# Convolution of the attention output: three TensorE rounds an image, the fourth slice on VectorE

**Profile.** The page is one execution under the profiler, slowest core; times in us unless marked ns, Lnnn a source line. Parts: engine busy times, 40 slices in busy tenths (PEclk is TensorE's granted clock), DMA queues, the critical chain, the costliest instruction groups (busy, mean ns, idle before and its releaser), DMA issues.

```text
span 3058.4 us, 65921 instructions
## 1 busy us (share of the span) xinstructions
PE 2921.1 (96%) x27966; PEld 1604.5 (52%) x27966; DVE 2202.3 (72%) x2692; ACT 1606.1 (53%) x2743; POOL 1790.3 (59%) x845
## 2 busy tenths in 40 slices
PE   5999999999999999999999999999999989999994
PEld 3455555565555555555555555555555553555454
DVE  5788888868778888588888886888777555324554
ACT  3566666656666666366666665666555513131241
POOL 3777777757677777377777776777777720000000
PEclk9999999999999999999999999999999999999997
DMA  3000000000000000000000000000000011000002
GB/s 124 1 1 1 1 1 1 1 1 1 1 1 1 1 1 1 1 1 1 1 1 1 1 1 1 1 1 1 17 12 3 1 20 25 2 2 13 0 1 110
DMA packets 6643, 28.04 MB, mean 9 GB/s; under 512 B 864, under 2 KB 2272, under 8 KB 4320
## 3 DMA queue, kind: packets, MB, share of 16 engines
q1 hardware_dynamic: 6368, 24.00, 2.5%
HBM read 15.61 MB, written 8.39 MB: 8 GB/s over the span
## 4 chain that ended last, share of the span: by engine, by line
PE 93%; DVE 3%; issue 1%; ACT 1%; DMA 0%; POOL 0%; SPq 0%; ACTq 0%; POOLq 0%; DVEq 0%
PE pvo L1590 31%; PE st L1580 29%; PE mx L1559 9%; PE misc L1547 3%; PE mx L1693 3%; PE mx L1857 1%; PE st L1693 1%; PE mx L1818 1%; PE st L1712 1%; PE mx L1712 1%; PE st L1609 1%; DVE arena L940 1%; PE st L1780 1%; PE misc L1600 1%; PE mx L1609 1%
## 5 line engine op out<-in xcount | busy, mean ns | idle before, releaser
L682 ACT ACTIVATE arena<-st 128x512 f32<-128x512 f32 x2048 | 1214.2, 596 | 866.4 <-PE st L1580 847.9
L600 POOL TENSOR_TENSOR arena<-arena 128x1024 f32<-128x1024 f32 x640 | 1511.9, 2362 | 84.9 <-ACT arena L682 39.7
L940 DVE TENSOR_REDUCE arena<-mx 128x1 f32<-128x1024 f32 x1024 | 1200.2, 1214 | 303.0 <-PE mx L1559 294.0
L1590 PE MATMUL pvo<-arena 128*64 128x256 f32 x8192 | 1286.4, 385 | 1.5 <-ACT arena L682 1.4
L1580 PE MATMUL st<-arena 128*64 128x512 bf16 x8192 | 1276.5, 380 | 4.9 <-ACT arena L682 4.1
L1590 PEld LDWEIGHTS pvo<-arena 128*64 128x64 f32 x8192 | 598.5, 137 | 416.7 <-issue 132.9
L1580 PEld LDWEIGHTS st<-arena 128*64 128x64 bf16 x8192 | 508.5, 110 | 357.6 <-issue 34.8
L596 POOL TENSOR_TENSOR arena<-arena 128x1024 f32<-128x1024 f32 x64 | 151.0, 2359 | 584.2 <-ACT arena L682 584.2
L1559 PE MATMUL mx<-arena 64*64 64x512 bf16 x4096 | 323.8, 390 | 12.8 <-DVE arena L940 12.8
L618 POOL IOTA arena<- 128x256 f32 x1 | 0.3, 344 | 364.7 <-DVE X L1258 364.7
L1559 PEld LDWEIGHTS mx<-arena 64*64 64x64 bf16 x4096 | 74.9, 105 | 224.4 <-issue 132.7
(11 more groups left out here) (268 smaller groups left out, 1994.2 us busy)
## 6 DMA issues: line engine op xcount, KB each, us to landing
X<-in_x SPq DMA_DIRECT2D x8, 1024.0 KB, 12.7
out<-X SPq DMA_DIRECT2D x8, 1024.0 KB, 9.2
arena<-in_rel_table SPq DMA_DIRECT2D x8, 364.5 KB, 5.5
arena<-in_w_qkv_t SPq DMA_DIRECT2D x1, 768.0 KB, 11.9
arena<-in_w_t SPq DMA_DIRECT2D x2, 288.0 KB, 3.5
arena<-in_w_t SPq DMA_DIRECT2D x1, 384.0 KB, 3.2
arena<-in_w_t SPq DMA_DIRECT2D x2, 192.0 KB, 3.1
arena<-in_w_proj_t SPq DMA_DIRECT2D x1, 256.0 KB, 12.1
```

Source lines behind the costliest of these rows:

```text
L600: pool.tensor_tensor(acc_pool[:, :, :], acc_pool[:, :, :], prob[:, j % NBUF, :, :], ALU.add).then_inc(pool_sums, 1)
L682: act.activation(prob[:, j % NBUF, c % 2, :], st[:, c % 2, :], ACT.Exp, scale=SCALE0).then_inc(exp_done, 1)
L940: dve.tensor_reduce(part_max[:, u % SUBS, u // SUBS:u // SUBS + 1], mx[u % 2][:, :, :].rearrange("p r n -> p (r n)"), AX.X, ALU.max).then_ ...
L1590: last = pe.matmul(pvo[half * DH:(half + 1) * DH, 0:QB], v_sb[:, c, h * DH:(h + 1) * DH], prob[:, j % NBUF, c % 2, half * QB:(half + 1) * QB],
```

**Timings so far.**

| quantity | value |
|---|---|
| time, median of 3 runs | 3065.34 us (3065.12 to 3066.34) |
| the profiled execution's own time | 3060.17 us |
| its span | 3058.4 us |
| PE (TensorE matmul) busy | 2921.1 us, 96% |
| DVE (VectorE) busy | 2202.3 us, 72% |
| ACT (ScalarE) busy | 1606.1 us, 53% |
| POOL (GpSimd) busy | 1790.3 us, 59% |
| mean granted TensorE clock | 0.986 |

**Task.**

```python
def _dw_sep_conv(x, dw, pw):
    y = jax.lax.conv_general_dilated(x, dw, (1, 1), 'SAME', ..., feature_group_count=x.shape[1])
    return jnp.einsum('bchw,oc->bohw', y, pw)

h = _batchnorm(x, bn1_g, bn1_b)
qkv = _dw_sep_conv(h, qkv_dw, qkv_pw)            # first convolution, unchanged
...                                              # attention with 256 keys gives o
o = _dw_sep_conv(o, out_dw, out_pw)              # second convolution: the change acts on its depthwise part
out = o + x
```

**Change tried.** The second convolution of each image (`n` odd) has three TensorE rounds instead of four. The four blocks of slice 3 of each half are computed by VectorE: one `tensor_scalar` and eight `scalar_tensor_tensor` for each block, two blocks interleaved, into four 128x512 buffers (`side`) of their own. Block 0's last operation writes to `Z` directly. ScalarE moves blocks 3 and 1 (four copies of 32 partitions each) ahead of its copies of round 1, and block 2 (two copies of 64 partitions) ahead of those of round 2, because the partitions of these blocks have to be turned. In rounds 0 and 1 ScalarE also takes the two PSUM blocks that VectorE took, and in round 2 the two engines take two each, as before. The first convolution is left as it was.

```diff
+ROUNDS = CHUNKS - 1
+SIDE = (3, 1, 2, 0)
...
+        side = shared[:, 0:4 * TB].rearrange("p (a n) -> p a n", a=4)
...
+        def rounds(n):
+            return (CHUNKS, ROUNDS)[n % 2]
...
+        def taken_by_dve(n, q, a):
+            return a >= 2 and (n % 2 == 0 or q == ROUNDS - 1)
...
                 def take_conv(n):
 
-                    for q in range(CHUNKS):
-                        for a in range(2):
+                    for q in range(rounds(n)):
+                        for x in ((), (0, 1), (2,))[q] if n % 2 else ():
+                            move_side(n, x, SIDE[x])
+                        for a in range(4):
                             k, half, i, part = combo(q, a)
-                            act.wait_ge(conv_done, convs(n, q, a))
-                            act.activation(Z[:, k, i * TB:(i + 1) * TB], part, ACT.Copy).then_inc(z_by_act, 1)
+                            if not taken_by_dve(n, q, a):
+                                act.wait_ge(conv_done, convs(n, q, a))
+                                act.activation(Z[:, k, i * TB:(i + 1) * TB], part, ACT.Copy).then_inc(z_by_act, 1)
+
+                def move_side(n, x, a):
+                    k, i = a % KT, a // KT * CHUNKS + CHUNKS - 1
+                    act.wait_ge(side_ready, n // 2 * 3 + x + 1)
+                    rows = 2 * QR if a == 2 else QR
+                    for src in range(0, P, rows):
+                        to = (src + a * QR) % P
+                        last = act.activation(Z[to:to + rows, k, i * TB:(i + 1) * TB], side[src:src + rows, x, :], ACT.Copy)
+                        if src + rows < P:
+                            last.then_inc(side_moved, 1)
+                        else:
+                            last.then_inc(z_by_act, 1)
...
+                def side_blocks(n):
+
+                    dve.wait_ge(o_placed, (n // 2 + 1) * NTB * KT + KT)
+                    for x in (0, 2):
+                        for t, (dy, dx) in enumerate(TAPS):
+                            for y in (x, x + 1):
+                                a = SIDE[y]
+                                k, i = a % KT, a // KT * CHUNKS + CHUNKS - 1
+                                src = H[:, k, i * ROWS + dy:(i + 1) * ROWS + dy, dx:dx + IMG]
+                                acc = side[:, y, :].rearrange("p (r c) -> p r c", c=IMG)
+                                w = col("dw2", k * 9 + t)
+                                if t == 0:
+                                    last = dve.tensor_scalar(acc, src, w, None, ALU.mult)
+                                else:
+                                    dve.wait_ge(dve1_chain, chain1[0] - (0 if t == 8 and y > x else 1))
+                                    dst = acc
+                                    if t == 8 and a == 0:
+                                        dst = Z[:, k, i * TB:(i + 1) * TB].rearrange("p (r c) -> p r c", c=IMG)
+                                    last = dve.scalar_tensor_tensor(dst, src, w, acc, ALU.mult, ALU.add)
+                                if t < 8:
+                                    chain1[0] += 1
+                                    last.then_inc(dve1_chain, 1)
+                                elif a > 0:
+                                    last.then_inc(side_ready, 1)
+                                else:
+                                    last.then_inc(z_by_dve, 1)
...
                 def convolve(n):
 
-                    for q in range(CHUNKS):
+                    for q in range(rounds(n)):
...
-                        if n * CHUNKS + q >= 2:
-                            pe.wait_ge(z_by_act, (n * CHUNKS + q - 1) * 2)
-                            pe.wait_ge(z_by_dve, (n * CHUNKS + q - 1) * 2)
+                        if q >= 2:
+                            per_act, per_dve = ((2, 2), (4, 0))[n % 2]
+                            pe.wait_ge(z_by_act, z_act(n) + (q - 1) * per_act)
+                            if per_dve:
+                                pe.wait_ge(z_by_dve, z_dve(n) + (q - 1) * per_dve)
+                        elif n > 0:
+                            pe.wait_ge(z_by_act, z_act(n))
+                            pe.wait_ge(z_by_dve, z_dve(n))
```

More of the change, by code:

```diff
@@ L81 @@
 CHUNKS = NTB // 2
+ROUNDS = CHUNKS - 1
+SIDE = (3, 1, 2, 0)
+Z_ACT, Z_DVE = (2 * CHUNKS, 4 * ROUNDS - 2 + 3), (2 * CHUNKS, 3)
 FILL_ORDER = (0, 1, 3, 4, 5, 2, 6, 7)
@@ L356, in build @@
         zi_ready = sem("zi_ready")
+        side_ready = sem("side_ready")
+        side_moved = sem("side_moved")
         kv_ready = sem("kv_ready")
@@ L453, in combo, with z_act, z_dve @@
             return a % KT, a // KT, a // KT * CHUNKS + q, bank[(1 - q % 2) * 4 + a]
+        def rounds(n):
+            return (CHUNKS, ROUNDS)[n % 2]
         def convs(n, q, a):
-            return (n * CHUNKS + q) * 4 + a + 1
-        def z_ready(n):
-            return (n + 1) * CHUNKS * 2
+            return (n // 2 * (CHUNKS + ROUNDS) + n % 2 * CHUNKS + q) * 4 + a + 1
+        def z_act(n):
+            return n // 2 * sum(Z_ACT) + n % 2 * Z_ACT[0]
+        def z_dve(n):
+            return n // 2 * sum(Z_DVE) + n % 2 * Z_DVE[0]
+        def taken_by_dve(n, q, a):
+            return a >= 2 and (n % 2 == 0 or q == ROUNDS - 1)
         x_t = x.rearrange("b (k p) h w -> b p k (h w)", p=P)
@@ L717, in fill_h @@
                     if b > 0:
-                        act.wait_ge(conv_done, convs(2 * b - 1, CHUNKS - 1, 3))
+                        act.wait_ge(conv_done, convs(2 * b - 1, ROUNDS - 1, 3))
+                        act.wait_ge(z_by_dve, z_dve(2 * b))
+                        act.wait_ge(side_ready, b * 3)
                     for i in FILL_ORDER:
@@ L1112, in fill_h @@
                     if b > 0:
-                        dve.wait_ge(conv_done, convs(2 * b - 1, CHUNKS - 1, 3))
+                        dve.wait_ge(conv_done, convs(2 * b - 1, ROUNDS - 1, 3))
+                        dve.wait_ge(z_by_dve, z_dve(2 * b))
+                        dve.wait_ge(side_ready, b * 3)
                     for i in FILL_ORDER:
@@ L1119, in take_conv @@
                 def take_conv(n):
-                    for q in range(CHUNKS):
[L1122 to L1125, removed]
+                    if n % 2:
+                        side_blocks(n)
+                    for q in range(rounds(n)):
+                        for a in range(4):
+                            if taken_by_dve(n, q, a):
+                                k, half, i, part = combo(q, a)
+                                dve.wait_ge(conv_done, convs(n, q, a))
+                                dve.tensor_copy(Z[:, k, i * TB:(i + 1) * TB], part).then_inc(z_by_dve, 1)
@@ L1127, in downsample @@
                 def downsample(b):
-                    dve.wait_ge(z_by_act, z_ready(2 * b))
-                    dve.wait_ge(z_by_dve, z_ready(2 * b))
+                    dve.wait_ge(z_by_act, z_act(2 * b + 1))
+                    dve.wait_ge(z_by_dve, z_dve(2 * b + 1))
                     if b > 0:
@@ L1699, in queries @@
                 def queries(b):
-                    pe.wait_ge(z_by_act, z_ready(2 * b))
-                    pe.wait_ge(z_by_dve, z_ready(2 * b))
+                    pe.wait_ge(z_by_act, z_act(2 * b + 1))
+                    pe.wait_ge(z_by_dve, z_dve(2 * b + 1))
                     pe.wait_ge(wq1_ready, 2 * KT)
@@ L1772, in pointwise @@
                 def pointwise(b):
-                    pe.wait_ge(z_by_act, z_ready(2 * b + 1))
-                    pe.wait_ge(z_by_dve, z_ready(2 * b + 1))
+                    pe.wait_ge(z_by_act, z_act(2 * b + 2))
+                    pe.wait_ge(z_by_dve, z_dve(2 * b + 2))
                     for i in range(NTB):
```

**Predicted.** TensorE was taken to bound both stretches, each ended by its last round and VectorE's copies. Cutting a round saves 8.85 us an image, with the side work hidden: 3065.3 - 17.7 = 3047.6 us, range 3044 to 3052 us.

**Effect.** Run time went down by 0.6%.

| kernel | median | runs |
|---|---|---|
| before | 3065.23 us (3059.95 to 3066.34) | 4 |
| changed | 3045.90 us (3044.56 to 3047.56) | 4 |

The changed kernel takes 19.3 us less. The ratio is 0.994, with a 95% interval from 0.9929 to 0.9952. The profiled execution took 3047.56 us.

What follows compares the result with a forecast made beforehand.

Steps and rivals of the forecast that it cites:

- TensorE bounds the stretch, and a round is worth 8.85 us: Second convolution of each image: without the fourth round, the pointwise product can start 8.85 us earlier, 17.7 us in all.
- The forecast of 3047.6 us: Whole kernel: 3065.3 - 17.7 = 3047.6 us, range 3044 to 3052 us, chance 0.93 for faster by over 0.2%.
- VectorE needs 24.0 us for the side work: VectorE in each second convolution: four multiplies at 0.47 us and 32 multiply-adds at 0.69 us, 24.0 us.
- The nearest row: VectorE's multiply-adds: each priced at 0.69 us, the profile's time for a two-input operation.
- VectorE is done with it 4 us before the last round's blocks are ready for copying: VectorE's side work runs from about 2601.4 to about 2625.4 us, 4 us before round 2 is ready for copying.
- ScalarE's moves of the side results take at most 0.60 us each: ScalarE between the rounds: ten moves of at most 0.60 us, 6 us, the last ending at about 2626 us.
- The strongest slower case: VectorE's multiply-adds wait out each result at 1.3 us; stretch 6.6 us late per image, 3078.5 us; slower by over 0.2%: 0.03.
- The clock was taken as at or near full in both stretches: TensorE in both second-convolution stretches: clock at or near full, with no time allowed for a slower one.

**Why the prediction was right.**

The main cause is shown. The second convolution of each image lost one of TensorE's four rounds (a round is four 128x512 blocks), and what replaced it on VectorE and ScalarE ends before anyone needs it: VectorE was through with it 5.1 to 6.7 us before TensorE's last round was ready for copying. At full clock the stretch from the convolution's first matmul to the pointwise product's first went from 38.3 us to 29.4 us, at the slower clock from 39.8 us to 31.0 us: 8.8 to 8.9 us an image at equal clock, 17.7 us in two. Two comparisons of the kernels gave 19.3 us and 17.0 us. The side work and the new split of the copies, with all four rounds kept, gave a ratio of 0.9993 (0.9984 to 1.0003): they cost nothing, and whether they gain up to about 3 us stays open. Measured beside that kernel, the one with three rounds and the same side work, but each result waited out, took 15.1 us less (3044.64 against 3059.69 us). So the two rounds by themselves are worth about 15 us in whole runs of one comparison and 17.7 us in the traces at equal clock; the clock's scatter of 1.5 to 1.6 us a stretch is of the size of that difference. With the side work left out of the changed kernel, so that a quarter of the convolution's result was missing, the time moved by 0.3 us. Everything else in the change makes room for the cut; no run shows that it earns time itself.

Point by point:

- **TensorE bounds the stretch, and a round is worth 8.85 us.** That was read as the distance between VectorE's last copies of the third round and of the fourth, and it held once stretches of equal clock are compared (8.9 us at full clock, 8.8 us at the slower one). The forecast of 3047.6 us was 1.7 us above the median of 3045.9 us. That it came so close is in part luck: the kernel before scattered from 3059.76 to 3066.08 us in another comparison.
- **VectorE needs 24.0 us for the side work.** It needed 22.9 us: the multiply-adds started every 0.67 us, not 0.69, and the four multiplies took less too. One multiply-add lasts 746 ns from start to end, but with two blocks interleaved each begins before the one ahead has ended. The nearest row, a two-input operation of 693 ns, was a good price for a step, though not for the length of one operation. The Trainium skill, VectorE: DVE Perf Modes, section "The TRN2 errata — SBUF-src ops pay a fixed extra latency per instruction", gives (N + 151) / 0.96 ns for an fp32 tensor_tensor, an estimate of 691 ns at 512 elements. The trace agrees for that operation, with 693 ns; the multiply-add was 53 ns longer.
- **VectorE is done with it 4 us before the last round's blocks are ready for copying.** It was 6.7 us. 1.1 us of the difference is the shorter side work, and about 1.6 us is that TensorE's first round ran at the slower clock in that execution. In an execution where the clock stayed full it was 5.1 us.
- **ScalarE's moves of the side results take at most 0.60 us each.** This bound was wrong, though nothing hung on it. It came from copies out of PSUM (595 ns), and the moves read SBUF and lasted 628 ns. Ten of them took 5.20 + 1.28 = 6.5 us, not 6, and the last ended 23.5 us after the start, ahead of the last round's copies.
- **The strongest slower case: each result waited out, at 1.3 us a step.** The 1.3 us was a supposition that no row gave. With every multiply-add made to wait for the one just before it, a step took 0.78 us, the side work 26.6 us, and the kernel 3044.64 us. To reach the last round's blocks, the chain would have needed about 0.83 us a step at full clock (0.67 us and 5.1 us of room over 32 steps) and about 0.88 us at the slower one (6.7 us of room).
- **The clock was taken as at or near full in both stretches.** That step missed a term. In 10 of the 16 stretches profiled, the first 6 us ran at a mean granted clock of 0.72, which costs 1.5 to 1.6 us (31.0 against 29.4 us in the changed kernel); in the trace of the kernel before, the mean of 0.96 over the second stretch hid it. It fell on 7 of 10 stretches with the side work and on 3 of 6 without it, too few to say whether the side work makes it more frequent. Side by side, the kernels with and without side work differed by 0.3 us, so what it can add is small.

The change's smaller part turned out to be necessary: ScalarE also takes VectorE's PSUM blocks in the first two rounds. With that part alone undone the kernel took 3058.67 us, against 3044.64 us for a kernel with that part in place that was measured beside it. VectorE came to those blocks only after its side work, TensorE waited 5.3 and 3.6 us for the banks, and then began its third round at a lowered clock (a mean of 0.57 and 0.72 over 6 us).

**What to carry to other kernels.**

Where one engine bounds a stretch in equal rounds, as here, the worth of moving a round away is the distance between the ends of two rounds, provided that the helpers' work fits into the rounds that stay. Compare the helper's total with the release of the last round, not with the stretch's old length. A helper that gets a long block of work in an in-order queue can no longer serve the bounding engine's buffers meanwhile, so give those copies to an engine that is free; here forgetting it would have given back most of the gain (3058.67 us against 3045.90 us, with 3065.23 us before).

Compare stretches at equal granted clock before believing a difference of one or two microseconds.

**What the runs showed of the hardware.**

- The clock dips after a short pause, and not always. TensorE stood idle for 2.2 us (once 2.5 us) ahead of every second convolution, and in 10 of the 16 cases profiled the clock fell after it. In one execution of the changed kernel the clock stayed at 1.00 afterwards; in another, at the same place, it fell when TensorE had been at work again for about a microsecond (since 2606.48 us). Here are rows of that second one, from the pause on. The columns are the stretch and its length, busy us (instructions) of PE, PEld, DVE, ACT and POOL, then the mean granted clock, DMA share and GB/s:

```profile
2602.00:2606.00 4.00, 2.29 (x6) 0.67 (x4) 3.74 (x10) 1.08 (x2) 0.00 (x0) 1.00 0.01 2
2606.00:2608.00 2.00, 1.52 (x49) 0.90 (x65) 1.97 (x6) 0.00 (x0) 0.00 (x0) 0.92 0.00 0
2608.00:2610.00 2.00, 2.00 (x49) 1.01 (x33) 2.00 (x5) 0.00 (x0) 0.00 (x0) 0.50 0.00 0
2610.00:2612.00 2.00, 2.00 (x65) 1.17 (x35) 2.00 (x4) 0.00 (x0) 0.00 (x0) 0.73 0.04 8
```

  The 0.50 is the lower of the two levels, 1.2 GHz. The Trainium skill, TensorE: Matmul & The Clock Gate, section "What's actually happening", says that the sampling of TensorE's activity runs free of the kernel, so that at a kernel's start the same kernel is slowed for a different number of matmuls from run to run. These runs agree in that the same matmuls were slowed in one execution (143 records in 6 us) and not in another (199).
- A wait can cost more than its length. Pauses of 5.3 and 3.6 us inside the convolution were followed by 6 us at mean clocks of 0.57 and 0.72, another 4.3 us or so on top of the 8.9 us waited (an estimate, from 6 us times the missing share of the clock).
- VectorE reading the same image as TensorE, and writing all the while, did not slow TensorE: 198 to 200 matmul records in 6 us with VectorE fully busy, 195 to 199 with VectorE idle, all at full clock.
